# Maximum scores of the first attention as eight 64 x 32 products for each item instead of two 64 x 128 products

## The diff under test

Each item was two products: for either head (e) 64 contraction rows in one half of the array, with 128 queries as the stationary columns and 512 keys moving. Now the 128 queries are cut into four groups of 32 columns, with a product each, at the row tile of the head and the column tile of the group. The same values go to the same places of the same two banks. The order of items, the waits and the signal on the last product stay.

```diff
-                for e in range(2):
-                    rows, h = slice(HALF * e, HALF * e + HALF), p + 2 * e
-                    ins = nc.tensor.matmul(bank[:, e, :], QS[u % 4][rows, h, t * P:(t + 1) * P], KS[pair % 2][rows, h, chunk * BLK:(chunk + 1) * BLK],
-                                           start=True, stop=True, tile_position=(HALF * e, 0))
+                for k in range(0, P, DP):
+                    for e in range(2):
+                        rows, h = slice(HALF * e, HALF * e + HALF), p + 2 * e
+                        ins = nc.tensor.matmul(bank[k:k + DP, e, :], QS[u % 4][rows, h, t * P + k:t * P + k + DP],
+                                               KS[pair % 2][rows, h, chunk * BLK:(chunk + 1) * BLK],
+                                               start=True, stop=True, tile_position=(HALF * e, k), skip_group_check=True)
                 ins.then_inc(item_ready, 1)
```

## What the kernel has to compute

```python
q = rope(q); k = rope(k)
attn = einsum('bhnd,bhmd->bhnm', q, k) * scale
attn = softmax(attn, axis=-1)
out = einsum('bhnm,bhmd->bhnd', attn, v)
x = layernorm(x + out @ proj_w.T + proj_b)
```

## Baseline

| | |
|---|---|
| time, median of 3 runs | 3399.0 us (3394.78 to 3399.6) |
| time of the profiled execution | 3398.88 us |
| span of the profiled execution | 3397.1 us |
| granted TensorE clock, mean over the span | 0.963 of full speed |
| busy: TensorE matmul / VectorE / ScalarE | 3050.7 / 2604.2 / 2317.7 us |

### Profiler output for the unedited kernel

How to read it: one execution, slowest core, us unless ns; L and a number is a source line. 1 busy time by engine, 2 the same in 40 slices (tenths; PEclk the granted TensorE clock), 3 DMA queues, 4 the chain that set the end, 5 groups by cost and what they waited for, 6 DMA issues and landing times. The chain is left out here.

```text
span 3397.1 us, 66260 instructions
## 1 busy us (share of the span) xinstructions
PE 3050.7 (90%) x25426; PEld 1342.3 (40%) x25426; DVE 2604.2 (77%) x5080; ACT 2317.7 (68%) x4177; POOL 224.2 (7%) x661
## 2 busy tenths in 40 slices
PE   9669999999999999997993798989888989888988
PEld 6413333333333333325772444444444443434343
DVE  7688999999999999954772877776767676868445
ACT  3237888888888888884551576767676767676755
POOL 0220000000000000004652000000000000000000
PEclk9879999999999999999996899999999999999999
DMA  5520101010101010000336978888888888877321
GB/s 188 168 78 11 42 11 42 11 43 12 43 12 42 11 42 11 6 2 7 106 119 194 313 262 286 273 261 273 262 264 277 279 270 267 274 262 265 116 77 38
DMA packets 340346, 468.78 MB, mean 138 GB/s; under 512 B 28256, under 2 KB 314944, under 8 KB 337472
## 3 DMA queue, kind: packets, MB, share of 16 engines
q1 hardware_dynamic: 339456, 462.97, 41.8%
q10 hardware_dynamic: 576, 1.57, 0.2%
HBM read 249.18 MB, written 214.70 MB: 137 GB/s over the span
## 5 line engine op out<-in xcount | busy, mean ns | idle before, releaser
L573 DVE TENSOR_REDUCE b_MX<-b_pS 128x2 f32<-128x1024 f32 x1024 | 1204.9, 1221 | 132.9 <-PE b_pS L462 122.6
L556 ACT ACTIVATE b_PT<-b_pST 128x512 f32<-128x512 f32 x2048 | 1064.6, 602 | 221.7 <-PE b_pST L491 221.6
L491 PE MATMUL b_pST<-b_QS,b_KS 98*32 98x512 bf16 (+1 forms) x8192 | 629.5, 383 | 7.9 <-ACT b_PT L556 7.1
L1002 DVE TENSOR_REDUCE f_MX<-f_pS 128x1 f32<-128x512 f32 (+3 forms) x896 | 473.5, 584 | 104.3 <-PE f_pS L872 102.2
L965 ACT ACTIVATE f_PT<-f_pST 128x768 f32<-128x768 f32 (+3 forms) x480 | 339.9, 717 | 309.0 <-PE f_pST L910 305.9
L504 PE MATMUL b_pO<-b_PT,b_V 128*32 128x512 f32 x4096 | 531.6, 595 | 0.2 <-ACT b_PT L556 0.2
L491 PEld LDWEIGHTS b_pST<-b_QS,b_KS 98*32 98x32 bf16 (+1 forms) x8192 | 218.1, 95 | 535.4 <-ACT b_PT L556 391.9
L968 ACT ACTIVATE f_PT<-f_pST 128x1024 f32<-128x1024 f32 (+2 forms) x448 | 370.8, 865 | 82.8 <-PE f_pST L898 81.4
L462 PE MATMUL b_pS<-b_KS,b_QS 64*128 64x512 bf16 x2048 | 367.1, 394 | 62.8 <-DVE b_MX L573 30.7
L1008 DVE CUSTOM_DVE_ANT_0 f_BD<-f_pS,f_BD 128x384 f32<-128x384 f32 (+2 forms) x512 | 256.2, 529 | 143.0 <-PE f_pS L878 124.2
L872 PE MATMUL f_pS<-f_KS,f_QS 96*128 96x512 bf16 (+3 forms) x896 | 280.2, 355 | 55.3 <-DVE f_RB L998 29.1
(11 more groups left out here) (184 smaller groups left out, 2755.1 us busy)
## 6 DMA issues: line engine op xcount, KB each, us to landing
f_BD<-RS SPq DMA_DIRECT2D x128, 768.0 KB, 5.3
PS<-f_BD SPq DMA_DIRECT2D x112, 768.0 KB, 5.8
RS<-f_RB SPq DMA_DIRECT2D x128, 512.0 KB, 6.2
f_REL<-PS SPq DMA_DIRECT2D x128, 512.0 KB, 8.6
QKS<-a_PARTS SPq DMA_DIRECT2D x32, 384.0 KB, 4.4
b_QS<-QKS SPq DMA_DIRECT2D x384, 32.0 KB, 2.1
QKS<-m_PARTS SPq DMA_DIRECT2D x32, 384.0 KB, 4.4
f_QS<-QKS SPq DMA_DIRECT2D x192, 64.0 KB, 5.4
```

Of the source, the lines that this page charges most:

```text
L491: ins = nc.tensor.matmul(bank[k:k + DP, :], KS[u // UNITS % 2][rows, h, j * P + k:j * P + k + DP], QS[u % 4][rows, h, :], start=True, stop ...
L556: nc.scalar.activation(PT[s % PTS][:, h, :], pST[n % ST_BANKS][:, :], ACT.Exp).then_inc(st_taken, 1)
L573: nc.vector.tensor_reduce(part, pS[n % S_TILES][:, :, :], AX_X, ALU.max).then_inc(item_taken, 1)
L1002: nc.vector.tensor_reduce(MX[g % 2][:, h, 3 - cc:4 - cc], bank[:, 0:width], AX_X, ALU.max).then_inc(item_taken, 1)
```

## Forecast, written ahead of the run

TensorE's path from a late pair of items through score 3, the values and three scores to the next pair was taken to bound the kernel. Sum: 3399 - 22 (switching) + 7 (starts) = 3384 us, between 3335 and 3430.

## Timing with the edit

The kernel needs nearly the same time, 0.40% more.

The kernel after takes 3410.5 us (median of 15 runs, 3404.5 to 3420.3) against 3396.3 us for the kernel before beside it: a ratio of 1.0040, 95% interval 1.0029 to 1.0051, so 10 to 17 us slower. The profiled execution has a span of 3409.6 us. The stage of the change, from the first reduction of an item to the end of the last, goes from 1336.2 to 1348.4 us. The granted clock is the same in both, 0.963 in the mean and 1.00 from 300 to 1300 us.

A forecast was written before the change was run, and what follows sets the result against it.

The forecast's parts named there:

- equal columns would give back half of the switching: On TensorE's path around the items, all columns 32 wide save 0.1 us for each of 222 waits, 22 us.
- The rival by which the switch of rows costs as much as before: At the tile-shape switches around the items, nothing is saved: 3399 + 7 = 3406 us, chance 0.25.
- The term of the starts: Six more product starts per item on TensorE, some 6 ns each, delay an item by 0.03 us, 7 us in all.
- VectorE and TensorE hold each other up: Around the items, with only two banks, TensorE's path to the next pair sets when VectorE goes on; 222 waits, 122.6 us.
- the worst case of 3497 us: Eight products of an item stream at the pace of the four, 0.22 us for each four, adding 98 us.

## Looking back

### Why the prediction was wrong

The forecast was 3384 us, faster, since half of the time lost in switching tile shapes was to come back (0.1 us for each of 222 waits, 22 us) and only 7 us were to be lost on more starts. The kernel became slower by 0.40% (0.29 to 0.51), to 3410.5 us. That this lies within 3335 to 3430 us says little, for that range allowed either direction.

**The main cause.** An item is 128 queries by 512 keys of maximum scores for two heads; each step of 128 keys has a first and a second item, and each item waits until VectorE has reduced the item before the last. An item cut into eight products reaches VectorE 50 ns later (482 ns from its first start to the reduction, 432 before) and lets the next score begin 19 ns later (340 for 321 ns), while nothing is streamed faster. Both delays lie on the loop from a second item that waited for its bank to the first item of the next step and its reduction, which closes once in two steps. By these distances the loop grew by 66 ns; two steps took 5073 ns instead of 5008 where no turn of the maxima or outputs is near. VectorE's idle time ahead of its reductions grew by 12.7 us (132.9 to 145.6) of the 14 us lost. That such delays alone have this price was measured: two products of 96 columns repeated behind each first item, or behind each second one, delay one of these two distances by 42 ns, and the kernel took 3407.4 and 3406.5 us beside 3396.7, with 42 ns more for two steps. With only the first item of a step split, two steps took 46 ns more, with only the second 16 ns: the two parts of the loop.

**The step that failed: equal columns would give back half of the switching.** The forecast took half of the switching to come from the columns. The switch into the items took 320 ns after and 323 before; the switch out did not shrink either (321 ns before, 340 after). A change from 128 rows to 64 costs as much as a change of both rows and columns. With items made of 96-row products, which take the tiles of the scores, the distances fell to 219 and 227 ns and the kernel to 3354.8 us (ratio 0.9873), so the switching was indeed worth what the forecast thought, some 43 us, and the change left all of it in place. A change of columns alone costs about the same: with only the first or only the second item of a step split, 0.1 us opened between the two items (341 and 319 ns at least, for 225) and the kernels took 3417.3 and 3415.9 us. The Trainium skill, TensorEngine Tiling (Array Packing), Key Properties, says "Changing tiling mode (not just tile) drains the TensorE"; these distances agree. The rival by which the switch of rows costs as much as before, 3406 us at a chance of 0.25, had this mechanism right, but with 7 us for the starts only half of the loss.

**The term of the starts was too small.** The forecast took 6 ns a start, 0.03 us for an item, 7 us in all, once for each wait. The eight starts are spread over 23 ns instead of 3, so a start costs less than that, some 3 ns. But this delay of 20 ns stands in the loop twice: ahead of the report of the first item, and ahead of the score behind the second item, which begins 316 ns after the last start in both kernels. The report came another 30 ns later than the last start explains (50 - 20), which no term held. The Trainium skill, TensorE: Matmul & The Clock Gate, The cost: per-tile semaphore tail, gives 4.7 ns of report for each tile. By this page six tiles more would be an estimated 28 ns, close to the 30 measured. With four products for an item (column tiles of 64) the same estimate is 9 ns, and 24 were measured (31 less 7 of later starts), so the traces bear the page out at eight tiles only.

**What held.** VectorE and TensorE hold each other up through the two tiles for items, and what is saved or lost on that path shows in the time. Eight products did not stream at half the pace: the smallest distance of two items is 225 ns in both kernels, so the worst case of 3497 us did not come.

**What stays open.** If every pair of steps grew by 65 ns, the 256 pairs would cost 17 us, but the stage grew by 12 us in the profiles (1336.2 to 1348.4 us). The steps show where the rest is: a unit of 16 steps (four heads, one sequence, 512 queries) grew by 0.42 us, 0.33 of it in the ten steps that nothing else disturbs and only 0.09 in the other six, among which the turns of the maxima and of the outputs lie. Which wait takes up the delay there, no run tells. Nor does one show why the change of rows alone costs as much as that of both, or why the report comes 30 ns later.

### What to carry to other kernels

With the tile shapes of this case, the gap between products of two shapes closed only when rows and columns of the tiles were both the same; making one of them equal gained nothing. Cutting a product into more tiles that stream beside each other is not free even where the streaming is: its last start and its report come later, and where another engine waits for it, those tens of ns count each time the loop closes. Before such a change, find the loop between the engines and how many steps it spans; a few repeated columns at the suspected place measure its price. When the total time is too noisy to tell two small edits apart, the distance over one turn of the loop in the trace can: here it mostly repeated within 5 ns, while the time of the unchanged rest of the program varied by 15 us.

### What the runs showed of the hardware

The report of an item depends on how the array is cut, not on the number of products alone. From the last start to the reduction that waited it is 429 ns with two products of 64 rows by 128 columns (432 - 3), 433 with four of 96 rows by 32 columns (443 - 10), 453 with four of 64 by 64 (463 - 10) and 459 with eight of 64 by 32 (482 - 23): 24 to 30 ns come where both rows and columns are cut. Why, no run here shows; the products of 96 rows also wrote one bank instead of two, which was not separated from this. Starts of products in different tiles follow each other by about 3 ns (23 ns over eight, 10 ns over four), and a weight load of 64 rows took 89 ns for 32 columns, 103 ns for 64 and 92 ns for 128.
